# Preparation stage of a graph network kernel: statistics and normalization moved, all slot one-hots on one engine

### What is the reference?

```python
def _layernorm(x, eps=1e-05):
    m, v = mean(x), var(x)
    return (x - m) / sqrt(v + eps)

x0, x1 = split_irreps(x)                       # x normalized
pre = irrep_linear(x, W_pre0, b_pre0, W_pre1)
n1 = sqrt(sum(x1 * x1, axis=-1) / 3.0)
g = silu(concat([x0, n1]) @ W_g1 + b_g1) @ W_g2 + b_g2
xg = merge_irreps(g[:, :MUL], x1 * g[:, MUL:, None])
x = irrep_linear(xg, W_nd0, b_nd0, W_nd1)
...                                            # messages along 40,000 edges, segment_sum by dst
x = x_in + gnn(...)
x = x + ffn(layernorm(x))                      # 8 experts, top 2
```

### What does the change do?

x is loaded in two halves, one by SyncE's queue and one by ScalarE's, the latter ahead of the weights. The statistics of x are taken right after the totals of the sort, and the mean and deviation become a scale and a shift with which ScalarE normalizes (L301's work before). Half of the ten groups are turned, and four of their n1 sums are placed among the sort's steps, before the first batch; ten batches instead of twenty stand in the front, seventy in the nodes, seven in each. ScalarE makes no slot one-hots any more, and the mask has a tile of its own in bf16.

```diff
-    LEAD = 3
+    EARLY = G // 2
-    NODE = ((3, 2, 2), (3, 2, 2), (3, 2, 2), (3, 2, 2), (3, 2, 2), (2, 2, 2), (2, 2, 2), (2, 2, 1), (2, 1, 1), (2, 1, 1))
+    NODE = ((3, 2, 2),) * G
...
-        mask = xT[0:EP, :, :, :].rearrange("p g c n -> p (g c n)")[:, 0:G * EC].rearrange("p (g c) -> p g c", g=G)
+        mask = sb("mask", [EP, G, EC], BF16)
...
         def node_batches(t, part):
-            first = G * FRONT + sum(sum(n) for n in NODE[:t]) + sum(NODE[t][:part])
+            first = (G - EARLY) * FRONT + sum(sum(n) for n in NODE[:t]) + sum(NODE[t][:part])
...
-        def on_act(b):
-            return b % 5 in (1, 3, 4)
...
         def _(sp):
-            sp.dma_start(keep["x"][:, :, :], a["x"].rearrange("(g p) d -> p g d", p=NG)).then_inc(x_in, 16)
+            x_by_group = a["x"].rearrange("(g p) d -> p g d", p=NG)
+            sp.dma_start(keep["x"][:, 0:G // 2, :], x_by_group[:, 0:G // 2, :]).then_inc(x_in, 16)
...
             dve.tensor_copy(small[:, 0, :], rank[:, :, EC - 1]).then_inc(totals, 1)
 
+            dve.wait_ge(x_in, 32)
+            for t in range(G):
+                ins = dve.bn_stats(stats[:, t, :], keep["x"][:, t, :])
+            link(ins)
+            for t in range(G):
+                ins = dve.bn_aggr(mv[:, t, :], stats[:, t, :])
+            ins.then_inc(var_done, 1)
+
             dve.wait_ge(prefixed, 1)
...
+            dve.wait_ge(std_done, 1)
+            link(dve.reciprocal(rstd[:, :], std[:, :]))
+            dve.scalar_tensor_tensor(shift[:, :], mv[:, :, 0], -1.0, rstd[:, :], ALU.mult, ALU.mult).then_inc(norm_ready, 1)
+
             for g in range(G):
                 ins = dve.scalar_tensor_tensor(rank[:, g, :], rank[:, g, :], small[:, 4, g:g + 1], mask[:, g, :],
                                                ALU.add, ALU.mult)
             link(ins)
+            norms(0)
             link(dve.tensor_tensor(rank[:, 0:5, :], rank[:, 0:5, :], rank[:, 5:10, :], ALU.add))
+            norms(1)
             link(dve.tensor_tensor(rank[:, 0:2, :], rank[:, 0:2, :], rank[:, 2:4, :], ALU.add))
+            norms(2)
             link(dve.tensor_tensor(rank[:, 0, :], rank[:, 0, :], rank[:, 1, :], ALU.add))
             link(dve.tensor_tensor(pos_i[:, :], rank[:, 0, :], rank[:, 4, :], ALU.add))
+            norms(3)
...
-            dve.wait_ge(x_in, 16)
-            for t in range(G):
-                ins = dve.bn_stats(stats[:, t, :], keep["x"][:, t, :])
...
-            for t in range(G):
-                dve.tensor_scalar(keep["acc"][:, t, :], keep["x"][:, t, :], mv[:, t, 0:1], rstd[:, t:t + 1],
-                                  ALU.subtract, ALU.mult).then_inc(xn_ready, 1)
 
             def batch(b):
                 k = b % RB
                 wait(dve, batch_summed, b - RB + 1)
-                if not on_act(b):
-                    n = b - act_batches(b)
-                    dve.tensor_tensor(in_slot[k][:, :, :], iota_slot[:, :].unsqueeze(1).to_broadcast([EP, CB, 128]),
-                                      slot16[:, b * CB:(b + 1) * CB].unsqueeze(2).to_broadcast([EP, CB, 128]),
-                                      ALU.is_equal).then_inc(slot_hot, 1)
+                dve.tensor_tensor(in_slot[k][:, :, :], iota_slot[:, :].unsqueeze(1).to_broadcast([EP, CB, 128]),
+                                  slot16[:, b * CB:(b + 1) * CB].unsqueeze(2).to_broadcast([EP, CB, 128]),
+                                  ALU.is_equal).then_inc(slot_hot, 1)
...
-            for t in range(G):
-                batches(front_batches(t))
+            norms(EARLY - 1)
+            for t in range(EARLY, G):
+                batches(front_batches(t - EARLY))
                 norms(t)
...
         def _(act):
+            act.dma_start(keep["x"][:, G // 2:G, :], a["x"].rearrange("(g p) d -> p g d", p=NG)[:, G // 2:G, :]
+                          ).then_inc(x_in, 16)
...
-                        for i in range(CB):
-                            ins = act.activation(off_slot[:, i, :], iota_slot[:, :], ACT.Square, scale=-1.0,
-                                                 bias=part[:, 1, b * CB + i:b * CB + i + 1])
-                        ins.then_inc(slot_off, 1)
-                        act.wait_ge(slot_off, n + 1)
-                        wait(act, batch_summed, b - RB + 1)
-                        act.activation(in_slot[b % RB][:, :, :], off_slot[:, :, :], ACT.Relu, scale=row_scale[:, 1:2],
-                                       bias=row_scale[:, 0:1]).then_inc(slots_act, 1)
...
-            act.wait_ge(parts_ready, 1)
+            act.wait_ge(norm_ready, 1)
+
+            def normed(t):
+                act.activation(keep["acc"][:, t, :], keep["x"][:, t, :], ACT.Identity, scale=rstd[:, t:t + 1],
+                               bias=shift[:, t:t + 1]).then_inc(xn_ready, 1)
+            for t in range(3):
+                normed(t)
             for t in range(G):
                 turned(t)
-                batches(front_batches(t))
+                if t + 3 < G:
+                    normed(t + 3)
...
             for t in range(G):
                 turned(t)
-                batches(front_batches(t))
+                if t >= EARLY:
+                    batches(front_batches(t - EARLY))
             pe.wait_ge(w_in, 16 * 20)
```

More of the change, by code:

```diff
@@ L93, in prepare @@
         in_slot = [sb(f"in_slot{k}", [EP, CB, 128], BF16) for k in range(RB)]
-        off_slot = sb("off_slot", [EP, CB, 128], BF16)
         small = sb("small", [EP, 5, G])
@@ L106, in prepare @@
         rstd = sb("rstd", [NG, G])
+        shift = sb("shift", [NG, G])
         eps_t = sb("eps_t", [NG, 1])
@@ L154, in prepare @@
         xn_ready = sem("xn_ready")
+        norm_ready = sem("norm_ready")
         split_hi = sem("split_hi")
-        slot_off = sem("slot_off")
         slot_hot = sem("slot_hot")
         slots_dve = sem("slots_dve")
-        slots_act = sem("slots_act")
         tiles_set = sem("tiles_set")
@@ L190, in node_batches @@
         def node_batches(t, part):
-            first = G * FRONT + sum(sum(n) for n in NODE[:t]) + sum(NODE[t][:part])
+            first = (G - EARLY) * FRONT + sum(sum(n) for n in NODE[:t]) + sum(NODE[t][:part])
             return range(first, first + NODE[t][part])
-        def on_act(b):
-            return b % 5 in (1, 3, 4)
-        def act_batches(n):
-            return sum(on_act(b) for b in range(n))
         @block.sync
@@ L249, in link, with norms @@
                 dve.wait_ge(dve_step, done[0])
+            def norms(t):
+                dve.wait_ge(sq_ready, t + 1)
+                wait(dve, n1_sum, t)
+                dve.tensor_tensor(n1a[:, :], sq[t % 2][:, 0, :], sq[t % 2][:, 1, :], ALU.add).then_inc(sq_sum, 1)
+                dve.wait_ge(sq_sum, t + 1)
+                dve.tensor_tensor(n1s[:, t, :], n1a[:, :], sq[t % 2][:, 2, :], ALU.add).then_inc(n1_sum, 1)
             dve.wait_ge(a_in, 16)
@@ L288, in _ @@
             dve.wait_ge(parts_ready, 1)
-            dve.wait_ge(x_in, 16)
-            for t in range(G):
-                ins = dve.bn_stats(stats[:, t, :], keep["x"][:, t, :])
-            link(ins)
-            for t in range(G):
[L295 to L299, removed]
-            for t in range(G):
-                dve.tensor_scalar(keep["acc"][:, t, :], keep["x"][:, t, :], mv[:, t, 0:1], rstd[:, t:t + 1],
-                                  ALU.subtract, ALU.mult).then_inc(xn_ready, 1)
             def batch(b):
@@ L306, in batch @@
                 wait(dve, batch_summed, b - RB + 1)
-                if not on_act(b):
-                    n = b - act_batches(b)
-                    dve.tensor_tensor(in_slot[k][:, :, :], iota_slot[:, :].unsqueeze(1).to_broadcast([EP, CB, 128]),
-                                      slot16[:, b * CB:(b + 1) * CB].unsqueeze(2).to_broadcast([EP, CB, 128]),
-                                      ALU.is_equal).then_inc(slot_hot, 1)
+                dve.tensor_tensor(in_slot[k][:, :, :], iota_slot[:, :].unsqueeze(1).to_broadcast([EP, CB, 128]),
+                                  slot16[:, b * CB:(b + 1) * CB].unsqueeze(2).to_broadcast([EP, CB, 128]),
+                                  ALU.is_equal).then_inc(slot_hot, 1)
                 for i in range(CB):
                     c = b * CB + i
-                    if i == 2 and not on_act(b):
-                        dve.wait_ge(slot_hot, n + 1)
+                    if i == 2:
+                        dve.wait_ge(slot_hot, b + 1)
                         dve.tensor_scalar(in_slot[k][:, :, :], in_slot[k][:, :, :], row_scale[:, 0:1], None, ALU.mult
@@ L432, in node @@
                     act.activation(hT[:, c, :], ps_g1[:, c, :], ACT.Silu, bias=bg1[:, c:c + 1]).then_inc(h_ready, 1)
-                batches(node_batches(t, 0))
                 act.wait_ge(pre_ps, t + 1)
@@ L444, in node @@
                     act.activation(gT[:, c, :], ps_g2[:, c, :], ACT.Identity, bias=bg2[:, c:c + 1]).then_inc(g_ready, 1)
-                batches(node_batches(t, 1))
```

(2 more changed lines are left out.)

### What did one profiled run look like?

How to read it: one execution, slowest core, us unless ns; L and a number is a source line. 1 busy time by engine, 2 the same in 40 slices (tenths; PEclk the granted TensorE clock), 3 DMA queues, 4 the chain that set the end, 5 groups by cost and what they waited for, 6 DMA issues and landing times. The chain is left out here.

```text
span 2218.0 us, 43345 instructions
## 1 busy us (share of the span) xinstructions
PE 1996.3 (90%) x11752; PEld 1535.3 (69%) x11752; DVE 1778.7 (80%) x4129; ACT 1597.7 (72%) x4331; POOL 1051.5 (47%) x1074
## 2 busy tenths in 40 slices
PE   2785899999999999999999999790999999999990
PEld 1564666666666666666666666580899999999990
DVE  8864799999999999999999999641666666666662
ACT  3985799999999999999999999320555555565550
POOL 0001888888888888888888887204000000000004
PEclk9877899999999999999999999755999999999995
DMA  2012545544454544455544544214756566665624
GB/s 70 17 33 65 161 152 157 156 153 151 153 158 156 154 154 151 155 157 156 152 151 154 158 155 151 106 59 120 279 190 215 200 209 205 207 202 205 214 96 148
DMA packets 128925, 337.56 MB, mean 152 GB/s; under 512 B 23212, under 2 KB 72681, under 8 KB 128729
## 3 DMA queue, kind: packets, MB, share of 16 engines
q0 software_dynamic: 46144, 169.09, 24.4%
q1 hardware_dynamic: 75159, 156.16, 21.2%
q10 hardware_dynamic: 7426, 10.08, 1.3%
HBM read 284.00 MB, written 29.99 MB: 142 GB/s over the span
## 5 line engine op out<-in xcount | busy, mean ns | idle before, releaser
L1458 PEld LDWEIGHTS ps_h<-xT,w 128*128 128x128 f32 x3264 | 408.8, 192 | 15.2 <-issue 4.0
L1458 PE MATMUL ps_h<-xT,w 128*128 128x256 f32 x3264 | 414.4, 284 | 4.1 <-DVE w L1397 4.1
L619 POOL DMA_INDIRECT rec<-in_rec,ids x332 | 345.5, 1041 | 101.2 <-DVE feat L739 94.5
L630 POOL DMA_INDIRECT rows<-node_rows,rec x332 | 321.6, 969 | 78.1 <-issue 77.5
L910 PE MATMUL ps_sum<-feat,oh 128*125 128x512 f32 x664 | 342.2, 597 | 5.7 <-DVE w L731 5.7
L639 POOL TENSOR_TENSOR v<-rows,w 128x384 f32<-128x384 f32 x332 | 327.8, 1013 | 32.2 <-DVE w L675 29.4
L1321 POOL DMA_INDIRECT acc<-y_slots,slot x20 | 25.1, 1256 | 638.8 <-ACTq L1239 633.0
L799 ACT ACTIVATE term<-rows,rec 128x128 f32<-128x128 f32 x996 | 323.6, 392 | 0.0
L739 DVE SCALAR_TENSOR_TENSOR feat<-feat,rec,v 128x128 f32<-128x128 f32 x996 | 287.3, 340 | 0.1
L1362 ACT ACTIVATE gate<-ps_h,raw 128x256 f32<-128x256 f32 x136 | 64.4, 474 | 251.5 <-PE ps_h L1458 251.5
L898 PE MATMUL ps_f<-w,z 64*128 64x512 f32 x664 | 242.0, 444 | 2.2 <-issue 1.9
(11 more groups left out here) (236 smaller groups left out, 4398.5 us busy)
## 6 DMA issues: line engine op xcount, KB each, us to landing
raw<-in_wc SPq DMA_DIRECT2D x136, 769.0 KB, 4.3
q0s<-tab SPq DMA_DIRECT2D x166, 125.0 KB
x_slots<-zero_slots SPq DMA_DIRECT2D x17, 512.0 KB, 6.0
xs_tile<-x_slots SPq DMA_DIRECT2D x17, 512.0 KB
y_slots<-y ACTq DMA_DIRECT2D x17, 512.0 KB, 3.2
rec<-in_rec,ids POOLq DMA_INDIRECT x332, 3.5
rows<-node_rows,rec POOLq DMA_INDIRECT x332, 4.5
x<-in_x SPq DMA_DIRECT2D x1, 2500.0 KB
```

Of the source, the lines that this page charges most:

```text
L619: pool.indirect_dma_start(out=rec[s % R][:, t, 0:REC], out_offset=None, in_=a["rec"], in_offset=bass.IndirectOffsetOnAxis(ap=keep["ids"][: ...
L630: pool.indirect_dma_start(out=rows[k][:, t, :], out_offset=None, in_=scratch["rows"], in_offset=bass.IndirectOffsetOnAxis(ap=rec[s % R][:, ...
L1458: ins = pe.matmul(ps_h[f % 4][:, h, :], w1[f % 4][:, i, at:at + 128], xT[k][:, x, c, :], start=(c == 0 and i == x), stop=(c == 3 and i == LO))
```

### What were the times without the change?

| | before |
|---|---|
| time, median of 3 runs | 2218.18 us (2217.57 to 2219.42) |
| profiled execution: its time, its span | 2219.74 us, 2218.0 us |
| busy in the span: PE, VectorE, ScalarE, GpSimd | 90%, 80%, 72%, 47% |
| x landed, statistics begin (L292) | 29.55 us |
| normalization (L301) begins, busy | 37.02 us, 4.65 us |
| first batch of one-hots (L309) | 41.58 us |
| last n1 sum (L333), first batch of the nodes | 73.04 us, 78.60 us |
| last tile one-hots (L318) end | 200.82 us |
| last table row to memory (L451, L209), `edges` begins | 203.47 us, 207.86 us |

### What did the forecast say?

The change was taken to act only in the preparation stage, mostly through VectorE's work: 14.6 us saved, 11 given back, 3.7 earlier; some six low-clock nodes losing about 1 each brought it near plus 1, 2219 us, within 2210 to 2228.

### Faster or slower?

Change in run time: +0.38%.

The changed kernel takes 2227.43 us (2225.08 to 2227.91) against 2218.17 for the kernel before (now the median of six runs): ratio 1.0038, 95% interval 1.0028 to 1.0049. It is 9.3 us slower; no change to speak of (2219, within 2210 to 2228) was forecast.

The account below looks back on a forecast made before the run.

Parts of the forecast that it names:

- the first part: Stage up to the first batch: forecast to end near 38.3 us instead of 41.58, with five groups already turned.
- The step that failed: Load of x: expected near 15 to 16 us, so statistics start after the totals at 16.15 instead of 29.55.
- A term put at nothing: Sort ahead of the statistics: totals taken at 16.15 us, with no added wait for source indices.
- The front: Ten batches and five sums take 20.5 us, the step table 5.3; nodes begin near 64, 14.6 saved.
- The nodes: Seven batches and two table operations, 13.3 us of VectorE each; ten are 133 against 122, giving back 11.
- TensorE's low clock: In the nodes TensorE's chain lengthens by 2.5 us, about 1 hidden; some six nodes lose about 1 each.
- The sum itself: Whole stage: 14.6 us saved, 11 given back, ending 3.7 earlier; with clock losses the kernel lands near plus 1.
- A late x: Preparation stage: a late x or a semaphore wait was said to cost a little more, without a figure.
- The rival: Set up after the measurement, no chance given: the 48 slot one-hots VectorE took over from ScalarE are the loss.

### Why the forecast of no change met a loss of 9.3 us

The main cause is that x came late. The change puts VectorE's statistics of x ahead of the rest of the sort, counting on x from two queues by then; x landed at 25.3 us, VectorE stood idle for 8.06 us, and what follows is nearly all VectorE's work in a row. Two runs show it. With x cut by partitions (112 of the 125 on one queue, 13 on the other) instead of five groups on each, the wait was gone and the kernel took 2219.80 us against 2227.43, level with the kernel before (ratio 1.0002). With the statistics put back behind the sort and the turns spread over the front, x as late as ever, it took 2221.61.

The stage has four parts: up to the first batch, the front (to the first batch of the nodes), the nodes (to the last tile one-hot), and the end (to the edge stage). Against the kernel before they changed by +4.75, -11.76, +15.49 and +1.58 us. The forecast had about -3.3, -11.2, +17 and nothing. So the first part holds nearly all of the miss.

Point by point:

- The step that failed: "with two queues I expect x near 15 to 16 us". It takes two queues to be about twice as fast as one, and no row was given for that. The kernel before already spoke against it: x alone moved at 128 GB/s with the packets' time only 0.33 of the 16 DMA engines', and with two queues both numbers stayed as they were. Two halves on the same third of the engines are no faster than the whole. x came 4 us earlier because it lost less of that rate to the weights, half of x now standing ahead of them in their queue: from 6 to 14 us x moved at 78 GB/s on average before, and at 128 after. The first batch was forecast for 38.3 us and began at 46.33, 8.0 us late, while the kernel came out 8.4 us above the forecast.
- A term put at nothing: the sort waits for the source indices, and they landed at 5.65 us instead of 4.55 beside the two halves of x. So the totals were done at 17.24 and not at 16.15.
- The front (ten batches, five sums, the step table) was forecast at 25.8 us and took 25.26. Right: a batch of 1.75 us, worked out from one batch before, measured 1.73.
- The nodes were forecast at 133 us of VectorE plus about 1 us in each of some six nodes for TensorE's low clock, 139 in all. They took 137.71: VectorE busy 132.18, and five waits of 5.5 us in all for the gates (factors that ScalarE makes for each node from TensorE's sums), at a mean granted clock of 0.85 (0.84 before). The sizes are right. That the low clock makes those waits fits where they stand, behind stretches of low clock, but no run changed the clock alone.
- The end was not in the sum: from the last one-hot to the edge stage 8.62 us instead of 7.04, at clock 0.50 (the lower of its two levels throughout) instead of 0.87.
- The sum itself does not come out as written: 3.7 us saved and six nodes at about 1 us each make plus 2.3, not plus 1, before the "little more" for a late x. A late x was named, but priced as a trifle.
- The range of 2210 to 2228 held the time with 0.6 us to spare. That is the width of the range, and luck, not the working: the term that decided the outcome was off by 10 us.

The rival, that the loss is VectorE's 48 extra slot one-hots, holds for another schedule. In the kernel before, moving them alone cost 13 us (2231.53): the front, already VectorE's, grew by 8.2 us, and in the nodes 31.3 us more of VectorE's work cost 4.0, since the rest filled its waits. In the changed kernel, giving three batches in five back to ScalarE returned only 2 us (2225.49), which the two intervals don't tell from nothing; with x cut by partitions as well it was 2218.98 against 2219.80 without. There nodes of seven batches take 137 us either way: with VectorE busy for 132 of them, or with VectorE waiting 38.7 us for ScalarE. Another placing of ScalarE's one-hots was not tried; in this one they held up the turns, and VectorE waited 4.7 us in the front for those.

Why no gain is left with x cut by partitions: the first batch still begins at 41.33 us (41.58 before). The source indices landed 4.2 us later than before (8.79 against 4.55), and x itself was in only at about 19 us. The 11.8 us that ten batches less saved in the front are more than given back in the nodes, 136.91 us for seventy batches against 122.22 for sixty. The stage ends at 210.49 us, 2.6 later than before, and the kernel is level only because the part behind it was 2.7 us shorter in the profiled execution, which no run explains. Whether a load that brings the indices first and x at the full rate would turn this into a gain was not tried.

### What carries over to other kernels?

Before a load is split over two queues, read the DMA share beside its GB/s: the share of 0.33 here went with a rate that a second queue did not raise, and cutting the same bytes another way did. Work that waits for a load belongs behind work that does not, unless a row shows that the load is there by then. When one engine's work nearly fills a stage, a wait at its head comes through to the kernel's time: here an idle 8.06 us at the head went with a loss of 9.3. Work given to an engine costs little where that engine waits and nearly its whole length where it does not: 31.3 us of one-hots cost 4.0 us in the nodes of the kernel before, 10.1 us of them cost 8.2 in its front.

### What was not expected of the hardware?

Over three times the DMA share did not give three times the rate. By groups, x moved alone at 128 GB/s at a share of 0.33. By partitions all loads together moved at 246 to 262 GB/s at about 1.1, and x in them at 170 to 200 GB/s, in the same 2 KB rows; the weights beside it have shorter rows. A share above 1 means that packets overlapped, so it does not count engines. What limits the rate there is open.

And a transfer issued first is not safe from one issued beside it or right behind it: the source indices, issued at 0.80 us in all three, landed at 4.55 us beside one queue of x and the weights, at 5.65 beside two halves of x by groups, and at 8.79 beside x cut by partitions.
